# The last edge pass: weights times values of two steps in one VectorE operation, and its one-hot two steps earlier

## The chip, the cores and the metric

The kernel runs on one core of a Trainium2 chip. The metric is the device time of one execution in microseconds (us). The engines are TensorE (PE in the profile; PEld is its load of stationary weights), VectorE (DVE), ScalarE (ACT), GpSimd (POOL) and SyncE (SP, which here only issues DMA transfers). Each engine works off its own queue of instructions in order, and they meet only through semaphores.

## The reference

One layer of a graph network: a graph attention over 6250 nodes and 100000 edges sorted by target node, a linear attention over the same nodes, and a mixture of eight dense experts on the sum. The change is in the graph attention's last step:

```
xn = layernorm(x)
q, k, v = xn @ Wq.T + bq, xn @ Wk.T + bk, xn @ Wv.T + bv         # 8 heads of 32
e = edge_attr @ We.T
alpha = sum(q[dst] * (k[src] + e), per head) / sqrt(32)
p = exp(alpha - segment_max(alpha, dst)[dst])
s = segment_sum(p, dst)
out = segment_sum((v[src] + e) * p / (s[dst] + 1e-16), dst)
x = x + out + xn @ Wskip.T + bskip + linear_attention(xn)
x = x + experts(layernorm(x))
```

## The kernel before

Nodes are held in 50 tiles of 125, edges in 800 tiles of 125. The graph attention walks over edges and nodes in 450 steps; each takes one pair of edge tiles (250 edges) and one node tile. A table worked out at the start (`walk`) says which pair and which node tile a step has; a pair that spans two node tiles comes twice.

In time the kernel has five parts: the projections of all nodes (to about 340 us), the first edge pass (scores of all edges, with the linear attention between its steps, to about 1900 us), the maximum and the exponential over each node's edges (to 1988 us), the last edge pass (1988 to 2508 us), and the experts (to the end).

The last edge pass is what the change touches. Its first edge pass has stored v[src] + e of each step in DRAM (`ve_d`, 256 KB a step). All engines run through the same 450 steps in iterations of SU = 6 (`d_body`, one in each engine's program); the first iteration is written out, the other 74 are a hardware loop (`Fori`). For step k, at place s = k mod 6:

- SP loads the step's v rows into `vg[:, s]` (L550, semaphore `v_in[s]`), once the multiplication of step k - 6 has read that buffer.
- ACT copies the pair's eight weights for each edge and its target node into `pv[:, s]` (L1177, `meta_ready`), once the sum of step k - 6 is done.
- A one-hot matrix `hot[:, s]` of 125 edges x 125 nodes for both tiles says which edge goes to which node of the tile. DVE makes it for s = 0 (L1648, one operation of 125x250), ACT for s = 1, 3, 5 (L1167, L1169, after a subtraction by POOL, L685), POOL for s = 2, 4 (L692).
- DVE multiplies v rows by weights into `pv[:, s]` (L1651, 125x512: two tiles of 256; `pv_ready`).
- PE sums: four matmul records a step (L930) of the one-hots against 264 columns of `pv` (256 values and the 8 weights, which give s), into one of three PSUM banks in turn (`sum_done`). It needs the one-hot, `pv_ready`, and that the bank has been read.
- DVE adds the bank to the node tile's row of `acc` (L1640, 125x264, `acc_done`). It runs LAG = 2 steps behind: step k's multiplication is followed by the addition of step k - 2. Two additions may meet the same node tile, so each waits until the one before has ended (`wait(dve, acc_done, k)`).

Once an iteration, behind the multiplication of s = 0, DVE's queue loads six registers from SBUF with the node tiles of the next additions (L1654, a TENSOR_LOAD). DVE's order in one iteration is thus: one-hot 0, multiplication 0, register load, addition 4 of the iteration before, multiplication 1, addition 5, multiplication 2, addition 0, and so on to multiplication 5, addition 3, and the loop's branch (L1660).

Of the kernel before, what the change touches and what calls it, by code (L numbers as in the profile page):

```python
# [25 lines left out]
ALU = mybir.AluOpType  # L26
# [3 lines left out]
N, E_, D, ED = 6250, 100000, 256, 64  # L30
H, C = 8, 32
T = 125
# [11 lines left out]
SU = 6  # L44
SI = STEPS // SU
# [11 lines left out]
PV = D + H  # L57
# [6 lines left out]
LAG = 2  # L64
LAGH = 2
BY_DVE = {0: 1}
BY_ACT = {1: 1, 3: 2, 5: 3}
BY_POOL = {2: 1, 4: 2}
KV = 128 + H // 2
# [11 lines left out]
def wait(eng, sem, value):  # L81

    if isinstance(value, int) and value <= 0:
        return
    eng.wait_ge(sem, value)
# [18 lines left out]
def build(nc, a, out):  # L104
    ctx = ExitStack()
    with ctx:
        def sb(name, shape, dt=F32):
            return ctx.enter_context(nc.sbuf_tensor(name, shape, dt))

        def sem(name):  # L110
            return ctx.enter_context(nc.semaphore(name))
# [34 lines left out]
        iota = sb("iota", [T, T])  # L146
# [42 lines left out]
        def carve(start, *shape, parts=128):  # L189

            size = int(np.prod(shape))
            if start is not None:
                used[0] = start
            at = used[0]
            used[0] += size
            assert used[0] <= 11240, used
            flat = region_s[0:parts, at:at + size]
            if len(shape) == 1:
                return flat
            names = "abcd"[:len(shape)]  # L200
            return flat.rearrange(f"p ({' '.join(names)}) -> p {' '.join(names)}",
                                  **{n: s for n, s in zip(names[:-1], shape[:-1])})
# [44 lines left out]
        jb_all = carve(None, STEPS, parts=T)  # L247
# [21 lines left out]
        vg = carve(0, R, 2, D)  # L269
        pv = carve(None, R, 2, D + H + 1, parts=T)  # L270
        hot = carve(None, SU, 2, T, parts=T)
# [59 lines left out]
        meta_ready = sem("meta_ready")  # L331
        v_in = [sem(f"v_in{r}") for r in range(R)]
        hot_dve, hot_act, hot_pool = sem("hot_dve"), sem("hot_act"), sem("hot_pool")
        place_ready, pv_ready, sum_done, acc_done = sem("place_ready"), sem("pv_ready"), sem("sum_done"), sem("acc_done")
# [16 lines left out]
        def tile_pair(ref, place):  # L351

            return ref[:, bass.ds(place, 2, CH), :]
# [235 lines left out]
        def _(pool):  # L589
# [88 lines left out]
            def d_body(it):  # L678
                for s in range(SU):
                    if s in BY_DVE:  # L680
                        continue
# [4 lines left out]
                                                     ALU.subtract)  # L686
                    if s in BY_ACT:
                        placed.then_inc(place_ready, 1)
# [13 lines left out]
        def _(pe):  # L702
# [216 lines left out]
            def sums(k, s, it):  # L919
                if s in BY_ACT:  # L920
                    pe.wait_ge(hot_act, it * len(BY_ACT) + BY_ACT[s])
                elif s in BY_POOL:
                    pe.wait_ge(hot_pool, it * len(BY_POOL) + BY_POOL[s])
                else:
                    pe.wait_ge(hot_dve, it * len(BY_DVE) + BY_DVE[s])
                pe.wait_ge(pv_ready, k + 1)
                bank = psum[0:T, 4 + s % 3, 0:PV]
                wait(pe, acc_done, k - 2)
                for w in range(2):
                    last = mm(bank, hot[:, s, w, :], pv[:, s, w, 0:PV], start=(w == 0), stop=(w == 1))  # L930
                last.then_inc(sum_done, 1)
# [111 lines left out]
        def _(act):  # L1043
# [119 lines left out]
            def act_hot(it, s):  # L1163

                act.wait_ge(place_ready, it * len(BY_ACT) + BY_ACT[s])
                for w in range(2):
                    i = fn(hot[:, s, w, :], iota[:, :], ACT.Abs, bias=place_in[:, s, w:w + 1], scale=-1.0)  # L1167
                order(i)
                fn(hot[:, s], hot[:, s], ACT.Relu, bias=1.0, scale=-1.0).then_inc(hot_act, 1)  # L1169

            def d_body(it):
                act.load(regs, walk[0:1, 2, bass.ds(it * SU + LAGP, SU)])
                for s in range(SU):
# [3 lines left out]
                    copy(pv[:, s, :, D:D + H + 1], tile_pair(rec, place)[:, :, 0:H + 1]).then_inc(meta_ready, 1)  # L1177
                    if behind in BY_ACT and s >= LAGH:
                        act_hot(it, behind)
                    elif behind in BY_ACT and not (isinstance(it, int) and it == 0):  # L1180
                        act_hot(it - 1, behind)
# [71 lines left out]
        def _(dve):  # L1253
            tt, ts, stt = nc.vector.tensor_tensor, nc.vector.tensor_scalar, nc.vector.scalar_tensor_tensor
# [185 lines left out]
            for c in range(2):  # L1440
                order(nc.vector.tensor_copy(ksum[:, c:c + 1], psum[:, 6 + c, 128:129]))
                tt(kvbd[:, c, 0:128], psum[:, 6 + c, 0:128], blockm[:, :], ALU.mult)
                last = ts(kvbd[:, c, 128:KV], blockm[:, ::C], ksum[:, c:c + 1], None, ALU.mult)
# [191 lines left out]
            def add(k, s, reg):  # L1635
                j = dve.snap(reg, min_val=0, max_val=NT - 1)
                dve.wait_ge(sum_done, k + 1)
                wait(dve, acc_done, k)
                to = acc[:, bass.ds(j, 1), :].rearrange("p o f -> p (o f)")
                tt(to, to, psum[0:T, 4 + (s - LAG) % 3, 0:PV], ALU.add).then_inc(acc_done, 1)  # L1640

            def d_body(it):
                for s in range(SU):
                    k = it * SU + s
                    dve.wait_ge(meta_ready, k + 1)
                    if s in BY_DVE:
                        wait(dve, sum_done, k - SU + 1)
                        stt(hot[:, s], iota[:, :].unsqueeze(1).broadcast_to((T, 2, T)), jb_all[:, bass.ds(k, 1)],  # L1648
                            pv[:, s, :, D + H:D + H + 1].broadcast_to((T, 2, T)), ALU.add, ALU.is_equal).then_inc(hot_dve, 1)
                    dve.wait_ge(v_in[s], it * 16 + 16)  # L1650
                    tt(pv[:, s, :, 0:D].rearrange("p w (h c) -> p w h c", h=H), vg[0:T, s].rearrange("p w (h c) -> p w h c", h=H),  # L1651
                       pv[:, s, :, D:PV].unsqueeze(3).broadcast_to((T, 2, H, C)), ALU.mult).then_inc(pv_ready, 1)
                    if s == 0:
                        dve.load(regs, walk[0:1, 1, bass.ds(it * SU + LAGQ - LAG, SU)])  # L1654
                    if s >= LAG or not (isinstance(it, int) and it == 0):
                        add(k - LAG, s, regs[s])

            d_body(0)
            dve.wait_ge(acc_zero, 1)
            with dve.Fori(1, SI) as it:  # L1660
                d_body(it)
            dve.load(regs, walk[0:1, 1, STEPS + LAGQ - LAG:STEPS + LAGQ - LAG + SU])
            for s in range(LAG):
                add(STEPS - LAG + s, s, regs[s])
# [193 lines left out]
```

## Time and profile before

| what | us |
|---|---|
| median of 3 runs (3468.14 to 3493.67) | 3479.37 |
| the profiled execution: its own time | 3496.55 |
| its span, first to last instruction | 3493.6 |
| the last edge pass in it, about | 520 |
| one iteration of six steps, 75 of them, about | 6.9 |

The profile is one execution under the hardware profiler. In its rows an operation has a line of the kernel, an engine, a start and a duration; "idle before" is the time in which the engine stood still ahead of it, with the releaser that ended the wait. "issue" there means that the profile shows nothing that the engine waited for. DVEq is DVE's queue: register operations, waits and branches, which are not counted as busy. PEclk is the granted clock of TensorE as a share of 2.4 GHz.

### The profile page before, as it was taken

The page shows a single profiled execution, that of the slowest core. Times are in us where ns is not written, and L with a number is a line of the kernel's source. Part 1 is how long each engine was busy: PE and PEld are TensorE (multiplying, and loading weights), DVE is VectorE, ACT ScalarE, POOL GpSimd, SP SyncE. Part 2 cuts the span into 40 slices and gives each one's busy share as a digit, 9 for nine tenths or more (in the row PEclk, how much of TensorE's full clock was granted, in tenths as well). Part 3 has the DMA queues.
Part 4 walks back from the last instruction along what each step waited for, and adds up shares of the span by engine and source line. Part 5 has one row for each costly group of instructions (what it writes and reads, how often), then busy time and mean ns, then how long its engine had stood idle before and what let it go on. Part 6 is the DMA issues. An engine that isn't in the chain of part 4 may idle for free.

```text
span 3493.6 us, 72193 instructions
## 1 busy us (share of the span) xinstructions
PE 3174.9 (91%) x17312; PEld 2474.6 (71%) x17312; DVE 2786.1 (80%) x5697; ACT 1685.1 (48%) x4460; POOL 1634.2 (47%) x1816
## 2 busy tenths in 40 slices
PE   4998999999999999999998488888779999999999
PEld 3776666666666666666666355555579999999998
DVE  6775888888888988888889899999756666666665
ACT  1222334343344433333434355555457767777776
POOL 2222777777677777777776277777400000000000
PEclk9998899999999999999999699999889999999999
DMA  7345999999999999999998477777500000000000
GB/s 183 117 118 152 255 256 264 262 263 262 255 253 266 263 267 256 262 263 247 261 255 224 137 229 229 225 229 229 156 7 13 12 18 12 13 16 12 17 12 9
DMA packets 521309, 592.11 MB, mean 169 GB/s; under 512 B 188085, under 2 KB 397252, under 8 KB 520976
## 3 DMA queue, kind: packets, MB, share of 16 engines
q1 hardware_dynamic: 310618, 347.52, 34.2%
q0 software_dynamic: 202016, 232.77, 25.4%
q10 hardware_dynamic: 8473, 9.56, 0.9%
q8 instruction: 74, 1.21, 0.1%
q14 instruction: 128, 1.05, 0.1%
HBM read 425.31 MB, written 163.37 MB: 169 GB/s over the span
## 4 chain that ended last, share of the span: by engine, by line
PE 55%; DVE 14%; DMA 9%; issue 9%; SPq 5%; DVEq 3%; POOL 2%; ACT 1%; another core or an unknown queue 1%; ACTq 0%; POOLq 0%
PE psum L712 10%; PE psum L714 10%; PE psum L713 10%; PE psum L930 8%; PE psum L774 4%; PE psum L790 4%; DMA ve_d<-weights 3%; DVE weights L1460 2%; DVE part L1474 2%; PE psum L854 2%; DMA weights<-kv_tab,idx 2%; DVEq L1654 2%; DMA region_r<-kv_tab,idx 2%; POOL weights L642 2%; DVE region_s L1651 1%
## 5 line engine op out<-in xcount | busy, mean ns | idle before, releaser
L642 POOL DMA_INDIRECT weights<-kv_tab,idx x450 | 552.5, 1228 | 250.6 <-issue 162.8
L790 PE MATMUL psum<-region_x,weights 125*125 x1800 | 492.0, 396 | 68.4 <-issue 40.5
L1213 ACT ACTIVATE region_s<-psum,bns 128x250 f32<-128x250 f32 x800 | 402.9, 554 | 285.8 <-PE psum L714 285.8
L774 PE MATMUL psum<-we,weights 64*125 64x256 f32 x1800 | 524.8, 411 | 0.0
L1704 DVE TENSOR_TENSOR parts_h<-region_s,parts_h 128x500 fp32r<-128x500 f32 x400 | 269.8, 679 | 310.6 <-ACT parts_h L1217 283.2
L930 PE MATMUL psum<-region_s 125*125 125x264 f32 x1800 | 451.3, 400 | 70.9 <-DVE region_s L1651 70.9
L1093 ACT ACTIVATE weights<-psum,region_s 125x250 f32<-125x250 f32 x450 | 211.3, 469 | 594.9 <-PE psum L782 317.3
L930 PEld LDWEIGHTS psum<-region_s 125*125 125x125 f32 x1800 | 304.0, 187 | 218.1 <-DVE region_x L1640 69.4
L790 PEld LDWEIGHTS psum<-region_x,weights 125*125 125x125 f32 x1800 | 325.6, 192 | 170.5 <-issue 129.6
L774 PEld LDWEIGHTS psum<-we,weights 64*125 64x125 f32 x1800 | 299.7, 187 | 182.9 <-issue 154.4
L642 POOL DMA_INDIRECT kv_more<-kv_tab,idx x300 | 369.3, 1231 | 110.8 <-issue 83.2
L1460 DVE TENSOR_TENSOR weights<-weights,psum 125x1024 f32<-125x1024 f32 x225 | 274.1, 1218 | 63.5 <-DMA weights<-kv_tab,idx 24.3
L1651 DVE TENSOR_TENSOR region_s<-region_s 125x512 f32<-125x512 f32 x450 | 308.4, 685 | 0.5 <-issue 0.5
L692 POOL TENSOR_SCALAR region_s<-iota,region_s 125x125 f32<-125x125 f32 x300 | 281.3, 949 | 14.7
L712 PE MATMUL psum<-parts_x,wx_up 128*128 128x250 f32 x800 | 233.4, 292 | 26.2 <-DVE wx_low L1696 26.2
L1217 ACT CAST parts_h<-region_s 128x500 fp32r<-128x500 f32 x400 | 244.2, 610 | 15.1
L1640 DVE TENSOR_TENSOR region_x<-region_x,psum 125x264 f32 x450 | 190.6, 424 | 50.0 <-issue 47.3
L712 PE MATMUL psum<-wx_up,parts_h 128*125 128x256 f32 x800 | 226.3, 283 | 1.8 <-DVE region_s L1734 1.8
L714 PE MATMUL psum<-parts_x,wx_low 128*128 128x250 f32 x800 | 226.4, 283 | 0.0
L713 PE MATMUL psum<-parts_x,wx_up 128*128 128x250 f32 x800 | 225.8, 282 | 0.0
L714 PE MATMUL psum<-wx_up,parts_h 128*125 128x256 f32 x800 | 225.5, 282 | 0.0
L714 PE MATMUL psum<-parts_h,wx_low 128*128 128x250 f32 x800 | 225.5, 282 | 0.0
(249 smaller groups left out, 7485.9 us busy)
## 6 DMA issues: line engine op xcount, KB each, us to landing
region_s<-ve_d SPq DMA_DIRECT2D x450, 256.0 KB, 3.0
ve_d<-weights SPq DMA_DIRECT2D x225, 256.0 KB
ve_d<-kv_more SPq DMA_DIRECT2D x150, 256.0 KB
weights<-in_attr_t SPq DMA_DIRECT2D x450, 62.5 KB
ve_d<-region_r SPq DMA_DIRECT2D x75, 256.0 KB
kv_tab<-region_s SPq DMA_DIRECT2D x50, 224.0 KB
region_s<-ab_d SPq DMA_DIRECT2D x450, 1.0 KB
weights<-kv_tab,idx POOLq DMA_INDIRECT x450
```

What stands on the lines that cost most here:

```text
L642: nc.gpsimd.indirect_dma_start(kg[r][0:T, w, :], None, kv_tab, bass.IndirectOffsetOnAxis(idx[:, r, w:w + 1], 0)).then_inc(gathered[r], 16)
L692: compared = nc.gpsimd.tensor_scalar(hot[:, s, w, :], iota[:, :], place_in[:, s, w:w + 1], None, ALU.is_equal)
L712: mm(to, lhs[0], rhs[0], start=start, stop=False)
L713: mm(to, lhs[0], rhs[1], start=False, stop=False)
L714: return mm(to, lhs[1], rhs[0], start=False, stop=stop)
L774: last = mm(psum[0:T, s % 2, w * D:(w + 1) * D], att_b[:, s % RP, w * T:(w + 1) * T], we[:, :], start=True, stop=True)
L790: last = mm(psum[0:T, 2 + s % 2, w * D:(w + 1) * D], hott[:, s % RA, w * T:(w + 1) * T], q_all[:, bass.ds(j, 1), :].rearrange("p o d -> p ...
L930: last = mm(bank, hot[:, s, w, :], pv[:, s, w, 0:PV], start=(w == 0), stop=(w == 1))
L1213: last = fn(fh[:, layer, o, :], psum[:, bk + e % 2, o * BN:(o + 1) * BN], ACT.Relu, bias=bns[:, layer, 1, col:col + 1], scale=bns[:, layer ...
L1460: tt(rows4, rows4, psum[0:T, s % 2, :].rearrange("p (w d) -> p w d", w=2).unsqueeze(2).broadcast_to((T, 2, 2, D)), ALU.add).then_inc(kv_ad ...
L1651: tt(pv[:, s, :, 0:D].rearrange("p w (h c) -> p w h c", h=H), vg[0:T, s].rearrange("p w (h c) -> p w h c", h=H), pv[:, s, :, D:PV].unsquee ...
L1704: tt(low[:, e % 2].rearrange("p c n -> p (c n)"), fh[:, layer].rearrange("p c n -> p (c n)"), up[:, e % 2].rearrange("p c n -> p (c n)").b ...
```

## The change

Only DVE's program of the last edge pass is written anew. The multiplications of two steps become one operation of 125x1024, at s = 0, 2 and 4; it waits for the weights of both and for both v buffers, and raises `pv_ready` by 2. The additions stay 450 and LAG stays 2, in the same places of the loop over s. The one-hot for s = 0 of an iteration is made in the iteration before, at s = 4 (`HOT_AT`), ahead of that place's multiplication; the first is made ahead of the first iteration. The last iteration, which has no next one, is written out.

```diff
+HOT_AT = 4
...
-            def d_body(it):
+            def first_hot(it):
+
+                k = it * SU
+                dve.wait_ge(meta_ready, k + 1)
+                wait(dve, sum_done, k - SU + 1)
+                stt(hot[:, 0], iota[:, :].unsqueeze(1).broadcast_to((T, 2, T)), jb_all[:, bass.ds(k, 1)],
+                    pv[:, 0, :, D + H:D + H + 1].broadcast_to((T, 2, T)), ALU.add, ALU.is_equal).then_inc(hot_dve, 1)
+
+            def d_body(it, last=False):
                 for s in range(SU):
                     k = it * SU + s
-                    dve.wait_ge(meta_ready, k + 1)
-                    if s in BY_DVE:
-                        wait(dve, sum_done, k - SU + 1)
-                        stt(hot[:, s], ...
-                    dve.wait_ge(v_in[s], it * 16 + 16)
-                    tt(pv[:, s, :, 0:D]..., vg[0:T, s]..., pv[:, s, :, D:PV]..., ALU.mult).then_inc(pv_ready, 1)
+                    if s == HOT_AT and not last:
+                        first_hot(it + 1)
+                    if s % 2 == 0:
+                        dve.wait_ge(meta_ready, k + 2)
+                        dve.wait_ge(v_in[s], it * 16 + 16)
+                        dve.wait_ge(v_in[s + 1], it * 16 + 16)
+                        two = pv[:, s:s + 2, :, :].rearrange("p r w f -> p (r w) f")
+                        tt(two[:, :, 0:D]..., vg[0:T, s:s + 2]..., two[:, :, D:PV]..., ALU.mult).then_inc(pv_ready, 2)
                     if s == 0:
                         dve.load(regs, walk[0:1, 1, bass.ds(it * SU + LAGQ - LAG, SU)])
                     if s >= LAG or not (isinstance(it, int) and it == 0):
                         add(k - LAG, s, regs[s])
...
+            first_hot(0)
             d_body(0)
             dve.wait_ge(acc_zero, 1)
-            with dve.Fori(1, SI) as it:
+            with dve.Fori(1, SI - 1) as it:
                 d_body(it)
+            d_body(SI - 1, last=True)
```

The programs of the other engines keep their order. In DVE's queue the loop's first multiplication and what follows it stand so before, with the semaphores that a row waits for in brackets (ISA and REGISTER_ALU are the queue's own work on registers and addresses, and waits; region_s holds `vg`, `pv` and `hot`, region_x holds `acc`):

```order
L1650 ISA
L1651 TENSOR_TENSOR region_s<-region_s 125x2x256 [waits v_in0]
L1654 ISA
L1654 TENSOR_LOAD region_s
L1636 ISA
L85 REGISTER_ALU [waits sum_done]
L1640 ISA [waits acc_done]
L1640 TENSOR_TENSOR region_x<-region_x,psum 125x264
L1645 REGISTER_ALU
L1651 TENSOR_TENSOR region_s<-region_s 125x2x256 [waits v_in1,meta_ready]
L1640 ISA [waits acc_done,sum_done]
L1640 TENSOR_TENSOR region_x<-region_x,psum 125x264
```

Multiplications and additions take turns, so that a multiplication stands between an addition and the next one's wait for it; the one-hot is the operation just ahead of these rows, the loop's first. The loop's head after the change, on the same engine (lines are those of the changed file, one or some ten further down):

```order
L1671 ISA
L1658 ISA [waits meta_ready]
L1661 TENSOR_TENSOR region_s<-region_s 125x4x256 [waits v_in1,v_in0]
L1664 ISA
L1664 TENSOR_LOAD region_s
L1637 ISA
L86 REGISTER_ALU [waits sum_done]
L1641 ISA [waits acc_done]
L1641 TENSOR_TENSOR region_x<-region_x,psum 125x264
L1641 ISA [waits acc_done,sum_done]
L1641 TENSOR_TENSOR region_x<-region_x,psum 125x264
L1657 REGISTER_ALU
```

The loop now begins with the wide multiplication, and two additions follow each other, the second behind its wait for the first. The same engine further down in the iteration, at s = 4 and to the loop's end:

```order
L1646 ISA
L86 REGISTER_ALU [waits meta_ready]
L1648 ISA [waits sum_done]
L1648 SCALAR_TENSOR_TENSOR region_s<-iota,region_s 125x250
L1657 REGISTER_ALU
L1661 TENSOR_TENSOR region_s<-region_s 125x4x256 [waits v_in4,v_in5,meta_ready]
L1637 ISA
L1641 ISA [waits acc_done,sum_done]
L1641 TENSOR_TENSOR region_x<-region_x,psum 125x264
L1641 ISA [waits acc_done,sum_done]
L1641 TENSOR_TENSOR region_x<-region_x,psum 125x264
L1671 REGISTER_ALU
```

Here the next iteration's one-hot has moved in ahead of the third multiplication, and the last operation before the branch is the second addition of a pair.

## Rows read from the trace of the kernel before

**Rows 1.** The page: its head, and the costliest groups' lines of the pass on DVE.
```profile
span 3493.6 us, 72193 instructions
...
L1651 DVE TENSOR_TENSOR region_s<-region_s 125x512 f32<-125x512 f32 x450 | 308.4, 685 | 0.5 <-issue 0.5
...
L1640 DVE TENSOR_TENSOR region_x<-region_x,psum 125x264 f32 x450 | 190.6, 424 | 50.0 <-issue 47.3
```

**Rows 2.** Who waited for whom in the pass: us in total, times, longest.
```profile
PE psum L930 <- DVE region_s L1651: 70.9, 149, 3.7
...
DVE region_x L1640 <- issue: 47.3, 73, 0.9
...
DVE region_x L1640 <- PE psum L930: 1.9, 3, 0.7
```

**Rows 3.** DVE in order of time, two iterations: start, duration, operation, [idle before].
```profile
2202.70 0.42 DVE L1640 TENSOR_TENSOR region_x<-region_x,psum 125x264 f32 x1
2203.11 0.48 DVE L1648 SCALAR_TENSOR_TENSOR region_s<-iota,region_s 125x250 f32<-125x250 f32 x1
2203.51 0.69 DVE L1651 TENSOR_TENSOR region_s<-region_s 125x512 f32<-125x512 f32 x1
2204.58 0.43 DVE L1640 TENSOR_TENSOR region_x<-region_x,psum 125x264 f32 x1 [0.39 <-issue]
2204.93 0.69 DVE L1651 TENSOR_TENSOR region_s<-region_s 125x512 f32<-125x512 f32 x1
2205.53 0.42 DVE L1640 TENSOR_TENSOR region_x<-region_x,psum 125x264 f32 x1
...
2209.72 0.57 DVE L1648 SCALAR_TENSOR_TENSOR region_s<-iota,region_s 125x250 f32<-125x250 f32 x1
2210.21 0.68 DVE L1651 TENSOR_TENSOR region_s<-region_s 125x512 f32<-125x512 f32 x1
2211.78 0.43 DVE L1640 TENSOR_TENSOR region_x<-region_x,psum 125x264 f32 x1 [0.89 <-issue]
...
2216.91 0.48 DVE L1648 SCALAR_TENSOR_TENSOR region_s<-iota,region_s 125x250 f32<-125x250 f32 x1
```

**Rows 4.** Line L1654, the register load: whole run; two iterations alone (min/median/max ns, starts).
```profile
L1654 DVEq TENSOR_LOAD <-region_s x75: 810/1399/1435, 1988.1 to 2500.0; - x75
...
L1654 DVEq TENSOR_LOAD <-region_s x1: 812/812/812, 2203.4 to 2203.4; - x1
...
L1654 DVEq TENSOR_LOAD <-region_s x1: 1406/1406/1406, 2210.0 to 2210.0; - x1
```

**Rows 5.** PE in order of time, one step alone and five in a row.
```profile
2204.33 1.15 PE L930 MATMUL psum<-region_s 125*125 125x264 f32 x4 [0.34 <-DVE region_s L1651]
2205.75 4.85 PE L930 MATMUL psum<-region_s 125*125 125x264 f32 x20 [0.27 <-DVE region_s L1651]
```

**Rows 6.** A stretch of the pass: us, busy of PE, PEld, DVE, ACT, POOL, PEclk, DMA.
```profile
2003.60:2500.00 496.40, 431.35 (x1727) 290.08 (x1728) 450.03 (x936) 292.55 (x1079) 360.24 (x648) 1.00 0.76 228
```

**Rows 7.** Lines L1460 and L1628, wider operations of the same kind: min/median/max ns.
```profile
L1460 DVE TENSOR_TENSOR weights<-weights,psum x225: 1206/1220/1223, 344.9 to 1892.2; 125x1024 f32<-125x1024 f32 x113
...
L1628 DVE TENSOR_TENSOR region_x<-region_x x5: 1460/1461/1461, 1963.2 to 1980.1; 128x1250 f32<-128x1250 f32 x5
```

**Rows 8.** DVE in order of time, the pass's last three additions (two of them behind the loop).
```profile
2506.47 0.42 DVE L1640 TENSOR_TENSOR region_x<-region_x,psum 125x264 f32 x1
2507.46 0.43 DVE L1640 TENSOR_TENSOR region_x<-region_x,psum 125x264 f32 x1 [0.56 <-DVE region_x L1640]
2508.10 0.43 DVE L1640 TENSOR_TENSOR region_x<-region_x,psum 125x264 f32 x1 [0.21 <-DVE region_x L1640]
```

**Rows 9.** DVE's queue around the loop's branch, by line, 2202.0 to 2204.7: first and last start.
```profile
L1640 DVEq FUSED_REGOPS  x2: 57/57/57, 2202.3 to 2204.5; - x2
...
L1660 DVEq COMPARE_BRANCH  x1: 56/56/56, 2202.5 to 2202.5; - x1
...
L1650 DVEq FUSED_REGOPS  x1: 53/53/53, 2203.1 to 2203.1; - x1
```

**Rows 10.** DMA issues of the pass: KB each, median us to landing.
```profile
region_s<-ve_d SPq DMA_DIRECT2D x443, 256.0 KB, 3.0
```

More of the change, by code:

```diff
@@ L1640, in add @@
                 tt(to, to, psum[0:T, 4 + (s - LAG) % 3, 0:PV], ALU.add).then_inc(acc_done, 1)
-            def d_body(it):
+            def first_hot(it):
[5 more added lines that the diff above has]
+            def d_body(it, last=False):
                 for s in range(SU):
                     k = it * SU + s
-                    dve.wait_ge(meta_ready, k + 1)
-                    if s in BY_DVE:
-                        wait(dve, sum_done, k - SU + 1)
-                        stt(hot[:, s], iota[:, :].unsqueeze(1).broadcast_to((T, 2, T)), jb_all[:, bass.ds(k, 1)],
-                            pv[:, s, :, D + H:D + H + 1].broadcast_to((T, 2, T)), ALU.add, ALU.is_equal).then_inc(hot_dve, 1)
-                    dve.wait_ge(v_in[s], it * 16 + 16)
-                    tt(pv[:, s, :, 0:D].rearrange("p w (h c) -> p w h c", h=H), vg[0:T, s].rearrange("p w (h c) -> p w h c", h=H),
-                       pv[:, s, :, D:PV].unsqueeze(3).broadcast_to((T, 2, H, C)), ALU.mult).then_inc(pv_ready, 1)
+                    if s == HOT_AT and not last:
[5 more added lines that the diff above has]
+                        two = pv[:, s:s + 2, :, :].rearrange("p r w f -> p (r w) f")
+                        tt(two[:, :, 0:D].rearrange("p q (h c) -> p q h c", h=H), vg[0:T, s:s + 2].rearrange("p r w (h c) -> p (r w) h c", h=H),
+                           two[:, :, D:PV].unsqueeze(3).broadcast_to((T, 4, H, C)), ALU.mult).then_inc(pv_ready, 2)
                     if s == 0:
```

## The prediction

> **What bounds the kernel now.** I read the page first, for the share of the two lines that the change touches, then the waits inside the last edge pass, then DVE's own order of time there. On the page the multiplication L1651 has 308 us of records and the addition L1640 191 us [rows 1]; the pass runs from 1988 to 2508 us [rows 4, 8], so with the one-hots they fill it. The waits say who is late: PE waits 71 us for the multiplication, DVE waits 47 us for "issue" ahead of an addition, and only 1.9 us for PE [rows 2]. So DVE sets the pace, and it has one idle place.
>
> The order of time shows that place and the rhythm [rows 3]. Within an iteration of six steps a multiplication starts an addition 0.60 us later (2204.93 to 2205.53), an addition starts a multiplication 0.35 us later (2204.58 to 2204.93). The records, 0.69 and 0.42, are about 0.08 longer than that: the next operation starts before the last one's record ends. An addition to the one-hot is 0.41 (2202.70 to 2203.11), the one-hot to its multiplication 0.40 or 0.49. Then comes the idle place: from the first multiplication to the next addition 1.07 in one iteration and 1.57 in the other, in place of 0.60. Between the two stands the register load L1654, in DVE's queue, which takes 0.81 or 1.41 [rows 4]; the addition needs its register. One-hot to one-hot is 6.61 us, and 7.19 in the next iteration: 6.90 in the mean, 75 times.
>
> PE's share of it is slack. One step alone is 1.15 us from its first matmul to its last one's end, five in a row take 4.85, or 0.97 each [rows 5], at a granted clock of 1.00, the upper of its two levels, 2.4 GHz [rows 6]: 5.8 us for six, under DVE's 6.9. So what DVE's chain costs per iteration is what the pass costs.
>
> **The change part by part.** Six multiplications become three, the six additions stay, but now stand in pairs, the one-hot moves from ahead of the loop's first multiplication to the place ahead of the third, and the register load stays behind the first multiplication.
>
> Merged multiplication. No row of 1024 elements with both operands in SBUF exists; the nearest are the 125x1024 addition of the first edge pass, one operand in PSUM, at 1.22 us, and the 128x1250 subtraction in SBUF at 1.46 [rows 7]. From 0.69 at 512 to 1.46 at 1250 is 1.05 ns an element, so 1024 take 0.54 more than 512: 1.14 from start to next start, against 2 x 0.60. That saves 0.06 a pair, 225 x 0.06 = 13 us; at worst (twice 0.60) nothing. The Trainium skill prices it higher: "VectorE: DVE Perf Modes", section "The TRN2 errata", puts some 150 cycles at 0.96 GHz on every instruction. By that, as an estimate, each of the 225 multiplications left out would give 0.157 us, 35 us in all; but the rows of this pass show most of a record's fixed part already under its neighbours, so the sum goes by 0.06.
>
> Two additions in a row. L1640 waits on acc_done, which the addition before it raises when it has ended. Today a multiplication of 0.60 us lies between two additions and hides that wait. In the change the second of each pair has nothing in front of it but the first. The trace has this case once without a register load, the last two additions of the pass: 2507.46 to 2508.10, 0.64 from start to start, 0.21 of it idle and put down to L1640 itself [rows 8]. As neighbours that overlap it would be 0.34. I take 0.64: it is the same line with the same wait. Queued behind it on DVE are the next multiplication, or the one-hot, and through them PE. Price 0.30 x 225 = 67 us. Bounds: nothing, if the wait hides, and not more than 0.98, the pair at 2506.47 and 2507.46, which has a register load in it.
>
> The loop's turn. Today the queue issues the iteration's last addition at 2202.3, goes through the branch at 2202.5, and the one-hot starts at 2203.11; the wide multiplication before it keeps the engine busy until 2202.70, so 0.4 us of those 0.8 are hidden [rows 3, 9]. After the change that last addition is the second of a pair: issued late, and started on an empty engine about 0.1 later (as the addition issued at 2204.5 that starts at 2204.58). The queue has about as many steps between the branch and the first operation as before, so 0.8 - 0.1 = 0.70 from that addition to the first multiplication. Bounds: 0.41 (as now) to 0.70; I take 0.70, because what covered it is gone.
>
> The register load. It now stands behind a multiplication of 1.14 us instead of 0.60, which would hide more of it. But the one-hot is gone from in front. Today the queue reaches the load while the one-hot runs, some 0.1 us ahead of the multiplication's start (load at 2203.4, multiplication at 2203.51) and 0.3 after the queue's step for that multiplication, L1650 at 2203.1 [rows 3, 4, 9]. With an empty engine the multiplication starts 0.1 after that step, so the load starts 0.2 after the multiplication. From the load's end to the addition is 0.33 today (2203.44 + 0.81 to 2204.58). So the addition comes 0.2 + 0.81 + 0.33 = 1.34, or 0.2 + 1.41 + 0.33 = 1.94, after the first multiplication. If the load still went ahead of it, 1.14 and 1.64. I take the first pair; the two durations alternate with the iteration, and the addresses read don't change, so I keep both.
>
> The moved one-hot. Where it stands now, an addition is 0.34 ahead of it and the multiplication 0.45 behind: the same 0.45 as before, not hidden, not gained. PE got nothing from its being early: at the step in question it waits for the multiplication [rows 2].
>
> Sum of one iteration: first multiplication to addition 1.34; three pairs of additions 3 x 0.64 = 1.92; addition to second multiplication and addition to one-hot 2 x 0.34 = 0.68; one-hot to multiplication 0.45; two multiplications to additions 2 x 1.14 = 2.28; turn 0.70. That is 7.37, and 7.97 with the long load: 7.67 in the mean against 6.90. 0.77 x 74 = **57 us more**. On the profiled execution's 3496.6 us that is 3553; it lies 17 us above the median of the three runs, and against that median the forecast is 3479.4 + 57 = **3536 us**.
>
> Is anything else late? With the first multiplication at 0 (load in the mean), the others start at 2.6 and 5.2, and each hands two steps to PE when it ends, 1.22 later. Sums 0 and 1 are done at about 2.5 and 3.5, their additions come at 3.8 and 4.4; sums 2 and 3 at 5.1 and 6.1, additions at 6.3 and 7.0. The narrowest gap is 0.9 us. Loads of the v rows wait for a multiplication too, now two at a time; 3.0 us to landing [rows 10] against more than 6 until the same buffer is multiplied again. ScalarE's copies of the weights come after the same sums as today. DVE stays the bound.
>
> **The rivals.** (a) The wait between two additions is hidden. The Trainium skill, "VectorE: DVE Perf Modes", section "The DRAIN you can't avoid", tells of operations chained with a semaphore after each that took as long as without, and advises fewer operations, not fewer semaphores; by that the change should pay. Here it would make a pair 0.34 instead of 0.64: 57 - 67 = 10 us less than before, 3469 us: not slower. It decides if the second addition starts under 0.5 us after the first. Against it stands the row with 0.21 us idle between the same two operations [rows 8]; for it, only that this is a single instance at the pass's end. If the load is hidden too (another 18 us), 3451; with the turn as well, 3430.
>
> (b) The pair stalls, but the turn or the load is covered as today: -0.29 x 74 = -21 us, or -0.25 x 74 = -18. That gives 3515 to 3518, and with both 3497. For it: the queue may run ahead of the engine further than I read. Against: the second addition's own wait holds the queue, and the branch stands behind it.
>
> (c) The pairs starve PE and it becomes the bound: sums come in two bursts with pauses. It needs the 0.9 us of slack above to vanish, for instance by a lower granted clock; at the lower level a step of 0.97 would be 1.94, six 11.6 us, (11.6 - 6.9) x 74 = 350 us more. The stretch from 2003.6 on shows 1.00 with PE waiting in every iteration [rows 6], so I give it little.
>
> **How the numbers follow.** Mine 0.66, (a) 0.13, (b) 0.17, (c) and other losses 0.04. The three runs before spread from 3468 to 3494, so a difference under about 1% (35 us, to 3514) can't be told from none. Range: the low end is (b) with both covers, 3497, and a little of the runs' scatter, 3494; the high end is mine with a multiplication that saves nothing, 3549, and the scatter of a median, 3560. What lies outside is (a), (c) and tails, under 0.2. Slower by over 1%: 0.62 of mine, 0.07 of (b), 0.04 of (c): 0.73. Within 1%: 0.04 of mine, 0.10 of (b) and 0.08 of (a): 0.22. Faster: the rest of (a), 0.05.
>
> **What the profile after would show.** The pass longer by some 57 us, from 520 to about 577; nothing moved elsewhere. Half of the 450 additions with idle time ahead put down to the addition itself, near 0.21 us each, 225 x 0.21 = 47 us. A record of about 1.22 us for the merged multiplication. First multiplication to the next addition 1.3 and 1.9 in turns; 0.7 from the last addition to the loop's first operation. PE waiting more for the multiplication, DVE hardly for PE. I am wrong if two additions stand 0.34 apart, if DVE waits for sums, or if PEclk falls in the pass.

## The result, and the profile after

| | us |
|---|---|
| before, median of 4 runs (3465.51 to 3493.67) | 3473.76 |
| after, median of 4 runs (3522.01 to 3543.9) | 3532.01 |
| ratio | 1.0165 (1.014 to 1.0189) |
| last edge pass, first one-hot to the end of the last addition, before | 1988.1 to 2508.5: 520.4 |
| the same after | 1978.1 to 2556.1: 578.0 |

The change makes the kernel slower by 58 us in the medians, where the prediction had 57, and the pass alone is longer by 57.6. Behind the pass both profiled executions take the same 985 us. Ahead of it the one after is 10 us shorter, in code that the change does not touch, so their spans differ by 47 us only. First the page of the kernel after: its head and the two lines that answer to [rows 1].

```profile
span 3541.0 us, 71813 instructions
...
L1661 DVE TENSOR_TENSOR region_s<-region_s 125x1024 f32<-125x1024 f32 x225 | 276.3, 1228 | 21.8 <-issue 21.6
...
L1641 DVE TENSOR_TENSOR region_x<-region_x,psum 125x264 f32 x450 | 192.1, 427 | 80.2 <-DVE region_x L1641 39.5
```

The multiplications' records fell from 308.4 to 276.3 us, and a reader of busy time alone would take this for a gain. The last column says otherwise: the additions' idle time rose from 50.0 to 80.2 us and has a new main releaser, the addition itself. The waits of the pass, as in [rows 2]:

```profile
PE psum L931 <- DVE region_s L1661: 109.3, 212, 4.3
...
DVE region_x L1641 <- DVE region_x L1641: 39.5, 187, 0.2
DVE region_x L1641 <- issue: 25.2, 36, 0.7
DVE region_s L1661 <- issue: 21.6, 72, 0.3
DVE region_x L1641 <- PE psum L931: 11.8, 42, 1.3
```

PE waits for the multiplication for 109 us in place of 71, so DVE sets the pace more than before. DVE's waits are of three kinds: 187 short ones between two additions, 36 long ones ahead of an addition (behind the register load), and 72 ahead of a multiplication (behind the loop's branch), where [rows 1] has one of 0.5 us. Most of the 42 put down to PE are of the first kind too. One iteration in order of time, from a first multiplication to the next one, shows each where it stands (columns as in [rows 3]):

```profile
2210.19 1.23 DVE L1661 TENSOR_TENSOR region_s<-region_s 125x1024 f32<-125x1024 f32 x1 [0.30 <-issue]
2212.13 0.43 DVE L1641 TENSOR_TENSOR region_x<-region_x,psum 125x264 f32 x1 [0.71 <-issue]
2212.77 0.43 DVE L1641 TENSOR_TENSOR region_x<-region_x,psum 125x264 f32 x1 [0.21 <-PE psum L931]
2213.12 1.22 DVE L1661 TENSOR_TENSOR region_s<-region_s 125x1024 f32<-125x1024 f32 x1
2214.26 0.42 DVE L1641 TENSOR_TENSOR region_x<-region_x,psum 125x264 f32 x1
2214.89 0.43 DVE L1641 TENSOR_TENSOR region_x<-region_x,psum 125x264 f32 x1 [0.21 <-DVE region_x L1641]
2215.24 0.47 DVE L1648 SCALAR_TENSOR_TENSOR region_s<-iota,region_s 125x250 f32<-125x250 f32 x1
2215.62 1.22 DVE L1661 TENSOR_TENSOR region_s<-region_s 125x1024 f32<-125x1024 f32 x1
2216.76 0.42 DVE L1641 TENSOR_TENSOR region_x<-region_x,psum 125x264 f32 x1
2217.40 0.43 DVE L1641 TENSOR_TENSOR region_x<-region_x,psum 125x264 f32 x1 [0.21 <-DVE region_x L1641]
2218.12 1.28 DVE L1661 TENSOR_TENSOR region_s<-region_s 125x1024 f32<-125x1024 f32 x1 [0.30 <-issue]
2219.48 0.43 DVE L1641 TENSOR_TENSOR region_x<-region_x,psum 125x264 f32 x1
```

Start to start: 1.94 from the first multiplication to its addition (long load), 0.64 for the pair, 0.35, 1.14, 0.63, 0.35, 0.38 from the one-hot to its multiplication, 1.14, 0.64, and 0.72 over the branch. That is 7.93 us; the next iteration begins with 1.36 in place of 1.94 and takes 7.34. The mean of all is 7.67. The third row's releaser reads PE, but the distance is the same 0.64: the profile names the semaphore that came last, and that need not be the one that was needed (run 1 has a clear case).

The register load itself has not changed (min/median/max ns, as in [rows 4]); nor has PE's clock in a stretch of the pass (columns as in [rows 6]), so rival (c) is out:

```profile
L1664 DVEq TENSOR_LOAD <-region_s x75: 809/1400/1425, 1978.3 to 2547.3; - x75
```

```profile
2003.00:2540.00 537.00, 435.62 (x1682) 294.75 (x1681) 443.03 (x700) 296.70 (x1050) 349.37 (x631) 1.00 0.65 205
```

### The profile page after: what moved, and what is told of

Its sections match the earlier page's. It is cut to its first block, busy times and chain, and to the rows that moved or that the text cites. A ratio compares the mean times of both kernels' runs of the same rounds, so it can differ in the third digit from the quotient of the medians.

```text
span 3541.0 us, 71813 instructions
## 1 busy us (share of the span) xinstructions
PE 3190.3 (90%) x17312; PEld 2489.7 (70%) x17312; DVE 2787.3 (79%) x5472; ACT 1705.0 (48%) x4460; POOL 1643.0 (46%) x1816
## 3 DMA queue, kind: packets, MB, share of 16 engines
q8 instruction: 74, 1.21, 0.2%
## 4 chain that ended last, share of the span: by engine, by line
PE 44%; DVE 17%; DMA 15%; issue 9%; SPq 5%; POOL 4%; ACT 2%; ACTq 2%; DVEq 2%; POOLq 0%
PE psum L713 10%; PE psum L715 10%; PE psum L714 10%; DMA ve_d<-weights 5%; DMA weights<-kv_tab,idx 5%; PE psum L931 3%; DVE weights L1461 3%; DVE region_s L1661 3%; PE psum L775 3%; PE psum L791 3%; DVE part L1475 2%; POOL weights L643 2%; DVE kv_more L1461 2%; DMA region_r<-kv_tab,idx 2%; ACTq L1173 1%
## 5 line engine op out<-in xcount | busy, mean ns | idle before, releaser
L931 PE MATMUL psum<-region_s 125*125 125x264 f32 x1800 | 469.1, 402 | 110.8 <-DVE region_s L1661 109.3
L931 PEld LDWEIGHTS psum<-region_s 125*125 125x125 f32 x1800 | 318.3, 188 | 261.5 <-DVE region_s L1661 127.9
L1661 DVE TENSOR_TENSOR region_s<-region_s 125x1024 f32<-125x1024 f32 x225 | 276.3, 1228 | 21.8 <-issue 21.6
L686 POOL TENSOR_TENSOR region_s<-region_s 125x2 f32<-125x2 f32 x375 | 200.8, 541 | 185.9 <-ACT region_s L1178 185.9
L1641 DVE TENSOR_TENSOR region_x<-region_x,psum 125x264 f32 x450 | 192.1, 427 | 80.2 <-DVE region_x L1641 39.5
```

The source lines that it names most:

```text
L1661: tt(two[:, :, 0:D].rearrange("p q (h c) -> p q h c", h=H), vg[0:T, s:s + 2].rearrange("p r w (h c) -> p (r w) h c", h=H), two[:, :, D:PV] ...
```

## The experiments

The theory is the prediction's: DVE's chain sets the pace; a pair of additions costs a wait, the turn and the load lose their cover, the merge itself gives next to nothing. Against it stand rival (a), that the wait costs nothing, and the possibility that the merged operation itself is at fault. All kernels compute the full reference. The runs together, each against the kernel before on the same chip; the iteration is the mean from one-hot to one-hot in the trace, without the first two:

| kernel | median, us | before, us | ratio (95%) | iteration, us |
|---|---|---|---|---|
| 1 one-hot moved, nothing merged | 3492.46 | 3476.89 | 1.0061 (1.0037 to 1.0084) | 7.18 |
| 2 merged, one-hot not moved | 3517.02 | 3476.89 | 1.0117 (1.0094 to 1.014) | 7.55 |
| 3 pairs in order, nothing merged | 3535.05 | 3476.89 | 1.0161 (1.0135 to 1.0187) | 7.70 |
| 4 one-hot between two additions | 3528.7 | 3476.89 | 1.0152 (1.0128 to 1.0177) | 7.60 |
| 5 two iterations a turn | 3511.68 | 3471.17 | 1.0114 (1.0095 to 1.0133) | 7.47 |
| 6 one pair of three merged | 3505.65 | 3471.17 | 1.0098 (1.0071 to 1.0124) | 7.30 |
| 7 as 6, table at 32-byte steps | 3509.07 | 3471.17 | 1.01 (1.0077 to 1.0123) | 7.39 |
| 8 before, table at 32-byte steps | 3470.45 | 3471.17 | 0.999 (0.9962 to 1.0019) | 6.92 |
| 9 as 4, ACT's one-hots later | 3506.5 | 3474.56 | 1.0096 (1.0069 to 1.0123) | 7.34 |
| 10 as 8, ACT's one-hots later | 3455.71 | 3474.56 | 0.995 (0.9931 to 0.9969) | 6.60 |
| 11 as 7, ACT's one-hots later | 3426.19 | 3474.56 | 0.9865 (0.9841 to 0.9889) | 6.33 |
| 12 before, ACT's one-hots later | 3468.83 | 3473.91 | 0.9992 (0.9978 to 1.0006) | 6.90 |

**1. The one-hot moved, nothing merged.** The multiplications stay single, one ahead of each addition.

```diff
-                    if s % 2 == 0:
-                        ... (one operation of 125x1024)
+                    dve.wait_ge(meta_ready, k + 1)
+                    dve.wait_ge(v_in[s], it * 16 + 16)
+                    tt(pv[:, s, ...], vg[0:T, s]..., ALU.mult).then_inc(pv_ready, 1)
```

> Only the one-hot is moved: six multiplications of 125x512 as before, one-hot of the next iteration at s = 4. My theory (DVE's own chain): the one-hot no longer covers the register load, so first multiplication to addition becomes 1.35 and 1.94 us (1.07 and 1.57 before): 0.32 more; the one-hot's 0.45 at the loop's head goes and 0.40 comes at s = 4; iteration 6.90 + 0.27, so about 3494 us. Rival (the earlier one-hot is harmless or helps, the loss is all the merge's): 3474 or less.

The time came as expected: +0.28 an iteration. The timeline of DVE over the branch (a last addition, the loop's first multiplication, the next addition):

```profile
2205.90 0.42 DVE L1641 TENSOR_TENSOR region_x<-region_x,psum 125x264 f32 x1
2206.32 0.71 DVE L1658 TENSOR_TENSOR region_s<-region_s 125x512 f32<-125x512 f32 x1
2208.16 0.43 DVE L1641 TENSOR_TENSOR region_x<-region_x,psum 125x264 f32 x1 [1.13 <-PE psum L931]
```

The turn still takes 0.42, since here a single addition and a multiplication stand ahead of the branch. But from the first multiplication to the addition it is now 1.84 (1.83 in the mean, 1.25 with the short load; 1.94 and 1.35 expected) where it was 1.57 and 1.07 [rows 3]: the one-hot had covered part of the load. Of the 0.28 this gives 0.21; the rest is small changes around the one-hot and the turn. The profile puts the idle 1.13 down to PE, but the sum that this addition needs had ended at 2206.25, while the register load (2206.43, 1.40 us) ended at 2207.83.

**2. Merged, the one-hot left at the loop's head.**

```diff
-                    if s == HOT_AT and not last:
-                        first_hot(it + 1)
+                    if s == 0:
+                        first_hot(it)
...
-            first_hot(0)
```

> Only the merge: three multiplications of 125x1024 and pairs of additions, one-hot at the loop's head as before. My theory: 0.63 between two additions of a pair, 0.76 over the loop's turn, but the one-hot and 1.14 of multiplication cover the load (1.14 and 1.64 to the addition): iteration about 7.40, 0.50 more than before, about 3511 us, so 20 less than with the moved one-hot. Rival (TensorE is starved by steps handed over in twos): as the whole change or worse, 3532, with DVE waiting for sums.

6 us over what was expected, 15 under the change. The addition to the one-hot over the branch is 0.72 (0.76 expected); first multiplication to addition is 1.26 and 1.85 and not 1.14 and 1.64: the late turn makes the queue late as well, so the one-hot covers less of the load than it does in the kernel before.

**3. The pairs without the merge.** Two single multiplications in a row, then two additions; the one-hot at the head, the register load behind the second multiplication.

```diff
-                        ... (one operation of 125x1024, with its waits)
+                        for r in (s, s + 1):
+                            dve.wait_ge(meta_ready, it * SU + r + 1)
+                            dve.wait_ge(v_in[r], it * 16 + 16)
+                            tt(pv[:, r, ...], vg[0:T, r]..., ALU.mult).then_inc(pv_ready, 1)
```

> The additions stand in pairs but the multiplications stay single (two of 125x512 in a row, each handed over by itself), one-hot at the loop's head, register load behind the second multiplication. My theory: the pairs alone cost it: 0.63 between two additions, turn 0.76; iteration about 7.64, about 3529 us, though nothing is merged. Rival (the merged operation or its handing over in twos costs it): near the kernel before, under 3485.

This settles which part of the change is at fault: the order of pairs alone, with no wide operation and the one-hot in its old place, costs 58 us. In its timeline (a record of two multiplications, then the pair):

```profile
2202.32 1.29 DVE L1660 TENSOR_TENSOR region_s<-region_s 125x512 f32<-125x512 f32 x2
2203.53 0.42 DVE L1641 TENSOR_TENSOR region_x<-region_x,psum 125x264 f32 x1
2204.16 0.43 DVE L1641 TENSOR_TENSOR region_x<-region_x,psum 125x264 f32 x1 [0.21 <-DVE region_x L1641]
```

Two single multiplications take 1.21, the merged one 1.14, and the pair 0.63 all the same. 221 of its 225 pairs have that idle 0.21 in the waits. Against run 2 the merge saves 0.15 an iteration, 0.05 a pair.

**4. The one-hot between the two additions of the second pair**, to fill that wait with an operation that is needed anyway.

```diff
-                    if s == HOT_AT and not last:
+                    if s == 3 and not last:
```

> The changed kernel with the one-hot put between the two additions of the second pair. My theory: it fills that pair's wait, so of 1.42 us from first addition to the multiplication about 1.08 is left: 0.34 x 74 = 25 us less than the changed kernel, about 3507. Rival (the gap between two additions is no wait that other work fills, but the addition's own cost): unchanged, 3532.

It missed: 3 us faster than the change where 25 were expected. The waits and DVE's timeline say why:

```profile
DVE region_s L1648 <- ACT region_s L1178: 14.2, 33, 0.7
```

```profile
2202.61 0.42 DVE L1641 TENSOR_TENSOR region_x<-region_x,psum 125x264 f32 x1
2203.45 0.48 DVE L1648 SCALAR_TENSOR_TENSOR region_s<-iota,region_s 125x250 f32<-125x250 f32 x1 [0.41 <-ACT region_s L1178]
2203.85 0.42 DVE L1641 TENSOR_TENSOR region_x<-region_x,psum 125x264 f32 x1
```

The one-hot does stand in the gap, and the second addition follows it without a wait, but the one-hot itself now waits for ACT's copy of the next iteration's first weights, in every second iteration. Why that copy is late is shown in run 6.

**5. Two iterations for each turn of the loop.**

```diff
-            with dve.Fori(1, SI - 1) as it:
-                d_body(it)
+            d_body(1)
+            with dve.Fori(1, SI // 2) as it:
+                d_body(it * 2)
+                d_body(it * 2 + 1)
```

> The changed kernel with two iterations written out in each turn of the hardware loop. My theory: where there is no branch, the last addition is followed by the first multiplication after about 0.35 instead of 0.73: 0.38 x 37 = 14 us less, about 3518. Rival (the 0.73 is the wait for the first multiplication's data, not the queue's branch): unchanged, 3532.

It came within 7 us. A second addition and the multiplication behind it, once inside the loop's body and once over the branch:

```profile
2205.20 0.43 DVE L1641 TENSOR_TENSOR region_x<-region_x,psum 125x264 f32 x1 [0.21 <-DVE region_x L1641]
2205.54 1.28 DVE L1661 TENSOR_TENSOR region_s<-region_s 125x1024 f32<-125x1024 f32 x1
...
2212.41 0.43 DVE L1641 TENSOR_TENSOR region_x<-region_x,psum 125x264 f32 x1 [0.21 <-DVE region_x L1641]
2213.03 1.23 DVE L1661 TENSOR_TENSOR region_s<-region_s 125x1024 f32<-125x1024 f32 x1 [0.19 <-issue]
```

0.34 without the branch, 0.62 with it (0.73 in the change): the turn is an exposed cost, and half the turns are half of it.

**6. One pair of three merged**, at s = 2, with the register load behind the wide multiplication and the one-hot between its two additions: one merge, no pair without a filler, the load covered by 1.14 us.

```diff
-                    if s % 2 == 0:
+                    if s == 2:
...
+                        dve.load(regs, walk[0:1, 1, bass.ds(it * SU + LAGQ, SU)])
+                    elif s != 3:
+                        ... (one operation of 125x512)
```

> A version that keeps what pays: only steps 2 and 3 are merged, the register load stands behind that wide multiplication (its six registers are those of the next six additions), the next one-hot fills the wait of the one pair of additions, and a single multiplication stands ahead of the iteration's last addition, so that the turn is covered. My theory: load hidden or nearly (1.14 and 1.49 us to the addition), no bare pair, turn 0.41: iteration 6.06 and 6.42, 0.66 under before, about 3425 us. Rival (TensorE's 5.8 us an iteration, or POOL's and ACT's one-hots, hold it back): 3450 to 3474, with DVE waiting for sums or weights.

The widest miss: slower than before by 34 us where 46 faster were expected. The same wait as in run 4, now five times as long (waits; then DVE in order of time):

```profile
DVE region_s L1648 <- ACT region_s L1178: 73.5, 68, 1.2
```

```profile
2204.03 0.43 DVE L1641 TENSOR_TENSOR region_x<-region_x,psum 125x264 f32 x1 [0.24 <-issue]
2205.66 0.48 DVE L1648 SCALAR_TENSOR_TENSOR region_s<-iota,region_s 125x250 f32<-125x250 f32 x1 [1.20 <-ACT region_s L1178]
```

What the copy waits for stands in ACT's queue: between ACT's last one-hot of an iteration (s = 3) and the copy lie the branch of ACT's own loop and ACT's own register load (L1173). Both from the trace, the load and then the copy:

```profile
L1173 ACTq TENSOR_LOAD <-region_s x1: 1332/1332/1332, 2203.7 to 2203.7; - x1
2205.22 0.39 ACT L1178 COPY region_s<-region_r 125x18 f32 x2 [1.68 <-PE psum L931]
```

The profile names PE, but the load ends at 2205.02, the copy starts 0.20 later, and DVE's one-hot 0.23 after the first copy's end: the same 0.20 and 0.23 in every iteration from 2005 to 2480 us. ACT stands idle there for 1.11 us with a short load and 1.69 with a long one. In run 4, DVE's one-hot waits behind all 31 long loads of ACT in that stretch, and behind none of the 31 short ones. So the turn and the load, the two costs that the change uncovered on DVE, lie open on ACT as well.

**7 and 8. The node tiles' table at 32-byte steps**, in run 7 for the kernel of run 6, in run 8 for the kernel before. The table's rows of six numbers lie 24 bytes apart; SP copies them to another tile 32 bytes apart ahead of the pass. Run 8 asks whether the load's two durations come from its address.

```diff
+        walk_8 = kv_more[0:1]....bitcast(I32)
...
-                        dve.load(regs, walk[0:1, 1, bass.ds(it * SU + LAGQ - LAG, SU)])
+                        dve.load(regs, walk_8[0:1, bass.ds(it * 8, SU)])
```

> As the version with one merged pair, and the six node tiles of an iteration are read from a copy of the table in which every iteration starts at a multiple of 32 bytes (before, 24 bytes apart). If the load's two durations come from the address, every load takes about 0.81 us and every iteration 6.06: about 3412 us, 13 less than with the table as it was. If they come from what runs beside it, they stay, and the time too.

> The kernel before, with nothing changed but the same copy of the table at steps of 32 bytes. If the address sets the load's duration: all at 0.81 us, every iteration 6.61 instead of 6.61 and 7.20 in turns, 0.295 x 74 = 22 us less, about 3452. If not: 3474.

Neither gained, though the load did what was asked: in run 8 all 75 are short, where [rows 4] has 0.81 and 1.40 in turns. Its load, then one line of its waits (2000 to 2490 us), then DVE at the loop's head:

```profile
L1661 DVEq TENSOR_LOAD <-kv_more x75: 803/808/832, 1960.7 to 2473.2; - x75
```

```profile
ACT region_s L1174 <- POOL region_s L692: 85.0, 104, 1.7
```

```profile
2209.19 0.42 DVE L1647 TENSOR_TENSOR region_x<-region_x,psum 125x264 f32 x1
2209.90 0.48 DVE L1655 SCALAR_TENSOR_TENSOR region_s<-iota,region_s 125x250 f32<-125x250 f32 x1 [0.29 <-ACT region_s L1184]
```

An addition to the one-hot is 0.71 where [rows 3] has 0.41: what the load gave back is lost over the branch, and the iteration stays at 6.92. The profile puts that idle 0.29 down to ACT's copy in 35 iterations and to "issue" in 34, but the copy had ended 0.3 or 0.9 us before. What comes late is the addition ahead of the branch: DVE's queue stands 0.34 us at its wait for PE's sum (0.05 in the kernel before), so the branch is reached late and nothing covers it. The sum in turn waits for ACT's one-hot of s = 3, and that for POOL's subtraction (L692 in this file):

```profile
2206.53 0.69 ACT L1174 ACTIVATE region_s<-iota,region_s 125x125 f32<-125x125 f32 x2 [1.24 <-POOL region_s L692]
2207.90 1.13 PE L937 MATMUL psum<-region_s 125*125 125x264 f32 x4 [0.22 <-DVE region_x L1647]
```

ACT's one-hot (two operations, the second not shown) ends at 2207.66, and PE's sum starts 0.24 later, here and within 0.04 in every iteration of the stretch; the sum ends at 2209.03 and DVE's queue goes on at 2209.07. (The profile names DVE's addition ahead of the sum; the one that PE needs had ended at 2206.8.) So a second bound of the same length lies under DVE's chain, over POOL, ACT and PE. In all, ACT's one-hot waits 85 us for POOL's subtraction (38 us in the kernel before). In ACT's queue the one-hot of step s stands behind the copy of step s + LAGH (2), so the copies after it wait with it.

**9 to 12. ACT's one-hots one copy later**, in the kernels of runs 4, 8, 7 and in the kernel before: if that place in ACT's queue is the second bound, the first three gain and the last alone does not, since there DVE's chain is as long.

```diff
-LAGH = 2
+LAGH = 3
```

> The changed kernel with VectorE's one-hot between two additions, as in the run before, and with ScalarE's one-hots one step later in its own order (LAGH = 3 instead of 2), so that its copy of the next iteration's first weights stands ahead of its one-hot for s = 3, which waits for POOL. If the gap between two additions is a wait that other work can fill, and the missing gain of the run before went into VectorE's one-hot waiting for those weights: that wait is gone and the iteration is 0.34 us under the changed kernel's 7.67, about 3507 us. If the gap can't be filled: 3525 to 3532 again.

> The kernel before with the node table at steps of 32 bytes and ScalarE's one-hots one step later. The table alone made every load short and gained nothing, since the one-hot then came late. If a second ring (POOL's one-hot for s = 2, its subtraction for s = 3, ScalarE's one-hot for s = 3, its copy of the next weights, VectorE's one-hot) of about 6.9 us holds the pace there: it is opened, every iteration 6.61, about 3452 us. If that ring is another (TensorE's sums, the v rows' loads): 3470 again.

> The version with one merged pair and the table at steps of 32 bytes, with ScalarE's one-hots one step later. It lost 0.7 to 1.3 us an iteration to the one-hot's wait for ScalarE's copy. If that wait came of ScalarE's order: about 6.1 us an iteration from VectorE's chain, TensorE at 5.8 close behind, 3412 to 3425 us. If it is TensorE or POOL itself: 3480 to 3510.

> The kernel before with nothing changed but ScalarE's one-hots one step later (LAGH = 3). If VectorE's own chain with its alternating register load sets 6.90 us, and the ring through POOL and ScalarE only lies just beneath: unchanged, 6.61 and 7.20 in turns, about 3474 us. If the ring set the pace of the kernel before: under 3460.

Runs 9, 10 and 12 came as expected; run 11 ended 1 us above its range, with an iteration of 6.33 where 6.1 was expected. Run 9 has what run 4 had been made for (25 us less than the change): DVE at the second pair, the one-hot between its additions, 0.34 and 0.39 apart and no wait. The later one-hots alone were not run on the change; there DVE waits for ACT's copy twice, for 1.3 us in all.

```profile
2205.51 0.42 DVE L1641 TENSOR_TENSOR region_x<-region_x,psum 125x264 f32 x1
2205.85 0.47 DVE L1648 SCALAR_TENSOR_TENSOR region_s<-iota,region_s 125x250 f32<-125x250 f32 x1
2206.24 0.42 DVE L1641 TENSOR_TENSOR region_x<-region_x,psum 125x264 f32 x1
2206.58 1.22 DVE L1661 TENSOR_TENSOR region_s<-region_s 125x1024 f32<-125x1024 f32 x1
```

Runs 8, 10 and 12 are the two edits to the kernel before, alone and together: the table alone 0.999, the later one-hots alone 0.9992, both 0.995. Neither counts while the other bound stands. In run 11 the wide multiplication stays and pays, 48 us less than before, the best of all kernels here. Its DVE in order of time, and a stretch of the pass (columns as in [rows 6]):

```profile
2206.13 1.22 DVE L1665 TENSOR_TENSOR region_s<-region_s 125x1024 f32<-125x1024 f32 x1
2207.26 0.42 DVE L1645 TENSOR_TENSOR region_x<-region_x,psum 125x264 f32 x1
2207.74 0.51 DVE L1652 SCALAR_TENSOR_TENSOR region_s<-iota,region_s 125x250 f32<-125x250 f32 x1
2208.18 0.42 DVE L1645 TENSOR_TENSOR region_x<-region_x,psum 125x264 f32 x1
```

```profile
2003.00:2400.00 397.00, 373.77 (x1505) 258.73 (x1504) 385.31 (x754) 248.40 (x940) 374.31 (x566) 1.00 0.82 249
```

The load costs nothing that can be seen behind the wide multiplication (1.13 to the addition), the pair's wait is filled, and DVE is busy for 385 of 397 us. POOL and PE are at 374 each, so the next bound is near: ahead of the iteration's last addition DVE's queue stands again at its wait for PE's sum, for about 0.4 us in every second iteration.

## Why the prediction was right

**The pair's wait** was taken at 0.64 from one instance [rows 8], and is 0.634 in the median over the whole pass: the largest term, 67 us. Run 3 shows that the order of pairs alone makes the loss, and run 9 that filling one wait of three takes 25 us of it away (25 expected, 0.34 x 74). So rival (a) is out. The rule of the Trainium skill that stood behind it ("VectorE: DVE Perf Modes", section "The DRAIN you can't avoid": in a row of eight copies a semaphore after each costs nothing extra) does not hold between these operations: 0.63 with the wait, 0.34 without.

The size was read off whole; the traces show that the wait itself is its smaller part. In the first edge pass of the kernel before, a multiplication (L1468) follows an addition (L1460) and waits for the semaphore that this addition raises, as the second of a pair does. One of 450 times:

```profile
1203.09 1.22 DVE L1460 TENSOR_TENSOR weights<-weights,psum 125x1024 f32<-125x1024 f32 x1
1204.35 0.69 DVE L1468 TENSOR_TENSOR weights<-weights,psum 125x512 f32<-125x512 f32 x1
```

That is 1.26 from start to start, where the merged multiplication, with a record of the same 1.22, hands on after 1.14 to an operation that need not wait: 0.12 for the wait, 0.03 of it idle (0.03 also in the median of the 450). In a pair the idle time is 0.21. There the queue has a step for the wait alone (L86) and behind it one for the address of the node tile's row (L1641), both after the first addition's end at 2214.68 and ahead of the second's start at 2214.89:

```profile
L86 DVEq EVENT_SEMAPHORE  x1: 21/21/21, 2214.7 to 2214.7; - x1
L1641 DVEq FUSED_REGOPS  x1: 57/57/57, 2214.8 to 2214.8; - x1
```

So of the 0.30, 0.12 is about the wait (an estimate from these two places) and the rest the queue's work held up behind it. A kernel with the address step ahead of the wait was not run.

**The merge itself** measured 1.135 from start to next start (1.14 forecast), against 2 x 0.60: 0.07 a pair by the rows, 0.05 by runs 2 and 3. By the Trainium skill's price (the same page, "The TRN2 errata") an instruction left out was, as an estimate, 0.157 us. The records show nearly that, 2 x 0.685 less 1.228 or 0.14; but from start to start only the 0.07 is gained.

**The turn** came at 0.73 where 0.70 was forecast. Run 5 shows that it is exposed, against rival (b): with the branch 0.62 to 0.73, without it 0.34.

**The register load** came at 1.35 and 1.94 (1.34 and 1.94 forecast). Run 1 shows that moving the one-hot away does most of this by itself (1.25 and 1.83). In the change it is partly lost anyway: put back, the one-hot buys only 0.12 (run 2 against the change), because the turn is late there.

**Small terms** were off and cancelled by luck: the one-hot to its multiplication 0.39 in place of 0.45, and an addition to the one-hot 0.45 in place of 0.34 in some iterations. The sum, 7.67, is the measured mean.

**What the prediction did not see**, and did not need for this change: its sentence that ScalarE's copies come after the same sums as today and that DVE stays the bound holds only while DVE's chain is long. With DVE's load made short (run 8), the way over POOL, ACT and PE takes the same 6.9 us as DVE's chain did before. In runs 4, 6 and 7 it reaches DVE by ACT's copy, behind ACT's own turn and register load, and the iterations are 7.60, 7.30 and 7.39. That is why these four missed. That ACT's one-hot in front of the copies is part of it, runs 9 to 12 show. That POOL's own one-hots, ahead of the subtraction in its queue, set that one-hot's date is read from the trace and was not tried; nor was a shorter register load on ACT, nor run 6 with later one-hots and the old table.

## What to carry to other kernels

An operation that stands between two dependent ones on an engine is a cover for their wait, and merging it with its neighbour takes the cover away: before merging, list what each small operation hides, price the bare pair from wherever the trace has one, and look for another operation that is needed anyway to stand there. Look also at what the queue still has to do behind such a wait. What a wider operation saves is two start-to-start distances less one, here 0.07 us, and not two records less one. When a stall has been shortened and the time stays, look for a second chain of the same length, and check a releaser that the profile names against the date at which it had ended; two edits that each measure nothing can pay together.

## What the runs showed of the hardware that was not expected

The load of six registers from SBUF takes 0.81 or 1.40 us by where its numbers lie, and not by the iteration: at 24-byte steps the two alternate [rows 4], at 32-byte steps in another tile all 75 take 0.80 to 0.83 (run 8). Run 6 reads the old table at the same 24-byte steps from 8 bytes further on (`LAGQ` in place of `LAGQ - LAG`), and the durations change places: its first four loads take 0.81, 1.43, 0.82 and 1.43, those of the kernel before 1.41, 0.83, 1.41 and 0.82. So within one tile the place of a row decides; the load also stands elsewhere in run 6's iteration, but in run 7, where it stands at that same place, all are short. What it is about a place that costs the time was not separated.

A wait for DVE's own last operation is not free, but small where nothing else stands behind it in the queue: 1.26 from start to start in the first edge pass (L1460 to L1468, kernel before), against 1.14 without a wait (merged multiplication, kernel after). Between two additions, with an address step behind the wait, it is 0.63 against 0.34.
